# Block means of the normed input, one key/value projection a level, transposed keys by PE transposes

**Trace summary.** How to read it: one execution, slowest core, us unless ns; L and a number is a source line. 1 busy time by engine, 2 the same in 40 slices (tenths; PEclk the granted TensorE clock), 3 DMA queues, 4 the chain that set the end, 5 groups by cost and what they waited for, 6 DMA issues and landing times.

```text
span 899.1 us, 24216 instructions
## 1 busy us (share of the span) xinstructions
PE 615.4 (68%) x10274; PEld 453.5 (50%) x10274; DVE 625.2 (70%) x1248; ACT 381.1 (42%) x905; POOL 312.9 (35%) x324
## 2 busy tenths in 40 slices
PE   3899999799999999999987899864300000000776
PEld 1688888476767667766756454654000000000665
DVE  6277876266667666757718633459999999998776
ACT  2666766443333333433133112255655554453134
POOL 6466665100010011001030002203678887788200
PEclk9999999899999999999998799996555555555587
DMA  5100000000000000000000040000000000000001
GB/s 192 20 9 13 15 15 12 3 3 3 11 7 3 6 11 3 3 3 3 4 2 2 0 97 0 1 1 2 0 0 1 0 0 0 0 0 1 1 1 47
DMA packets 8076, 11.14 MB, mean 12 GB/s; under 512 B 1296, under 2 KB 5648, under 8 KB 7840
## 3 DMA queue, kind: packets, MB, share of 16 engines
q1 hardware_dynamic: 7968, 9.60, 4.1%
HBM read 6.41 MB, written 1.08 MB: 8 GB/s over the span
## 4 chain that ended last, share of the span: by engine, by line
PE 54%; DVE 18%; issue 17%; POOL 6%; ACT 4%; DMA 1%; SPq 0%; POOLq 0%; DVEq 0%; ACTq 0%
PE PS L591 8%; PE PS L462 6%; PE PS L564 4%; PE PS L357 4%; PE PS L345 4%; PE PS L331 3%; PE PS L736 3%; PE PS L583 2%; PE PS L469 2%; POOL arena L1173 2%; PE PS L464 2%; PE PS L749 2%; DVE arena L642 2%; PE PS L295 1%; PE PS L750 1%
## 5 line engine op out<-in xcount | busy, mean ns | idle before, releaser
L653 DVE TENSOR_TENSOR arena<-PS,C 128x512 f32<-128x512 f32 x160 | 102.7, 684 | 86.3 <-PE PS L564 86.3
L953 PE MATMUL PS<-arena 64*64 64x8 f32 x112 | 8.4, 256 | 196.7 <-DVE arena L1338 192.7
L1070 ACT ACTIVATE arena<-arena 128x128 f32<-128x128 f32 x256 | 81.8, 390 | 94.7 <-DVE arena L1294 94.7
L953 PEld LDWEIGHTS PS<-arena 64*64 64x64 f32 x112 | 7.1, 213 | 199.4 <-DVE arena L1306 194.2
L706 POOL TENSOR_TENSOR arena<-arena 128x256 f32<-128x256 f32 x16 | 11.7, 731 | 263.6 <-DVE arena L673 263.6
L591 PEld LDWEIGHTS PS<-arena 128*64 128x64 f32 x2560 | 86.1, 137 | 32.2 <-issue 18.1
L591 PE MATMUL PS<-arena 128*64 128x18 f32 x2560 | 92.5, 211 | 0.0
L1156 POOL TENSOR_TENSOR arena<-arena 128x1024 f32<-128x1024 f32 x32 | 75.1, 2348 | 42.1 <-DVE arena L1294 42.1
L419 POOL TENSOR_TENSOR arena<-arena 128x512 f32<-128x512 f32 x64 | 66.5, 1039 | 51.9 <-DVE arena L402 51.3
L393 DVE TENSOR_TENSOR arena<-PS,C 128x512 f32<-128x512 f32 x64 | 43.8, 686 | 22.8 <-PE PS L331 22.8
L564 PE MATMUL PS<-arena 32*64 32x256 f32 x1280 | 55.0, 399 | 2.8 <-ACT arena L518 2.0
(11 more groups left out here) (254 smaller groups left out, 1493.4 us busy)
## 6 DMA issues: line engine op xcount, KB each, us to landing
W<-wpack SPq DMA_DIRECT2D x1, 2532.5 KB, 10.9
arena<-arena SPq DMA_DIRECT2D x128, 16.0 KB
arena<-carry_in SPq DMA_DIRECT2D x4, 512.0 KB, 8.3
X<-x SPq DMA_DIRECT2D x4, 256.0 KB, 3.8
out<-X SPq DMA_DIRECT2D x4, 256.0 KB, 2.3
C<-cpack SPq DMA_DIRECT2D x1, 529.0 KB, 6.4
wk<-wkT SPq DMA_DIRECT2D x1, 64.0 KB, 10.8
wv<-wvT SPq DMA_DIRECT2D x1, 64.0 KB, 11.3
```

The lines of the kernel that those rows point to most:

```text
L653: e.tensor_tensor(AT[n % 4].rearrange("p (b h t) -> p b h t", b=2, h=4), PS[:, b0:b0 + 2, 0:256].rearrange("p b (h t) -> p b h t", h=4), t ...
L1070: e.activation(Ra[:, cols], Rs[(t - 1) % 4][:, cols], ACT.Copy, scale=alp[:, t, h:h + 1]).then_inc(l_Ra, 1)
```

**Old kernel.**

| what | us |
| --- | --- |
| median of 3 runs | 907.2 (900.61 to 911.05) |
| span of the profiled execution | 899.1 |
| busy: PE, DVE, ACT, POOL | 615.4, 625.2, 381.1, 312.9 |
| all masks of the linear stage (VectorE, 160) | 102.7 |
| all products with the values of the linear stage (PE, 2560 records) | 92.5 |
| all subtractions of the local stage (GpSimd, 64) | 66.5 |

**Reference program.**

```python
def causal_block_mean(x, block):
    prefix = jnp.cumsum(x, axis=2)
    start = idx // block * block
    ...
    return (prefix - prev) / lengths          # mean from the block's start up to the position
...
q, k, v = heads(x @ Wq.T), heads(x @ Wk.T), heads(x @ Wv.T)      # 16 heads of 8
local_out = local_attention(q, heads(x @ Wkl.T), heads(x @ Wvl.T), 64)
glob = chunked_causal_linear_attention(q, k, v)      # phi(x) = elu(x) + 1 on q and k
for lvl in range(4):
    block = 2 ** (lvl + 1)
    k_lvl = causal_block_mean(k, block) @ haar_Wk[lvl].T
    v_lvl = causal_block_mean(v, block) @ haar_Wv[lvl].T
    glob = glob + scale_w[lvl] * chunked_causal_linear_attention(q, k_lvl, v_lvl)
```

**Patch.** The block means are no longer taken of the projected keys and values by matmuls with constant matrices. GpSimd takes them of the normed input (`block_means`, nine operations for each quarter of the positions): two quarters during the local stage, two during the linear stage. One matmul for each level then gives keys and values of a tile together (`FILLS`, 256 columns), straight into the form by position; the transposed keys come from five TensorE transpositions after phi, and a ScalarE copy. The combined weights and the first tile's preparation move into the local stage, and the clearing of one value buffer ahead of it. `finish(j, 0)` moves behind the tile's last mask. The query buffers `qbd` shrink from 16 to 4 column blocks, and the constant matrices of means leave the constants' load.

```diff
-        qbd = [take(NH * SEG).rearrange("p (h t) -> p h t", h=NH) for _ in range(2)]
+        qbd = [take(4 * SEG).rearrange("p (h t) -> p h t", h=4) for _ in range(2)]
...
+        hm_ = take((LV - 1) * NB * T)
+        hm = hm_.rearrange("p (l t) -> p l t", l=LV - 1)
+        hsum = take(SEG)
+        ephi = take(LV * P)
+        wkv5 = sb("wkv5", [P, 2 * LV * P])
+        wkv = wkv5.rearrange("p (l a n) -> p l a n", l=LV, a=2)
...
-                                         qbd[(j // 4) % 2][r, 4 * (g + i) + hh, t0:t0 + CH],
+                                         qbd[(j // 4) % 2][r, hh, t0:t0 + CH],
...
-                if u < 4:
-                    keep_warm(e, 7, (8, 6, 6, 4)[u])
+                if u == 0:
+                    keep_warm(e, 7, 4)
+                    e.matmul(PS[:, 7, :], w("Wk"), w("HBk"), start=True, stop=True).then_inc(b_comb, 1)
+                elif u == 1:
+                    keep_warm(e, 5, 6)
+                elif u == 2:
+                    e.wait_ge(b_w5, 1)
+                    e.matmul(PS[:, 7, :], w("Wv"), w("HBv"), start=True, stop=True).then_inc(b_comb, 1)
                 turn(u)
                 if u >= 1:
                     values(u - 1)
+                if u >= NU - 3 and u < NU - 1:
+                    prep_pe(e, 0, u - (NU - 3))
...
                 e.tensor_tensor(s, s, rowmax[:, u % 4, :].rearrange("p (h o) -> p h o", o=1).to_broadcast([P, 4, P]),
                                 ALU.subtract).then_inc(c_sub, 1)
+                if u >= 8 and u % 2 == 0 and u // 2 - 4 < 2 * HM_STEPS:
+                    block_means(e, *divmod(u // 2 - 4, HM_STEPS))
...
+            def combined(i):
+                e.wait_ge(b_comb, i + 1)
+                e.activation(wkv[:, 1:LV, i, :], PS[:, 7, :].rearrange("p (l n) -> p l n", l=LV - 1), ACT.Copy).then_inc(b_w5, 1)
...
                     copy_back(u - 1)
+                if u in (1, 3):
+                    combined(u // 2)
+            prep_act(e, 0, 0)
             copy_back(NU - 1)
...
+            for i in range(1, 5):
+                prep_act(e, 0, i)
+        HM_STEPS = 9
+        def block_means(e, q, i):
+            done = HM_STEPS * q + i
+            if i == 0:
+                e.wait_ge(ln_hT, q + 1)
+            if done > 0:
+                e.wait_ge(hm_s, done)
+            pair = lambda a: a.rearrange("p (n two) -> p n two", two=2)
+            src = hslice(q)
+            if i == 0:
+                m = e.tensor_copy(pair(hsum)[:, :, 0], pair(src)[:, :, 0])
+            elif i == 1:
+                m = e.tensor_tensor(pair(hsum)[:, :, 1], pair(src)[:, :, 0], pair(src)[:, :, 1], ALU.add)
+            elif i % 2 == 0:
+                l = i // 2
+                m = e.tensor_tensor(hm[:, l - 1, q * SEG:(q + 1) * SEG].rearrange("p (n t) -> p n t", t=16),
+                                    hsum.rearrange("p (n t) -> p n t", t=16),
+                                    inv[:, l - 1:l, :].to_broadcast([P, SEG // 16, 16]), ALU.mult)
+            else:
+                half = 2 ** (i // 2)
+                blocks = hsum.rearrange("p (n t) -> p n t", t=2 * half)
+                m = e.tensor_tensor(blocks[:, :, half:], blocks[:, :, half:],
+                                    blocks[:, :, half - 1:half].to_broadcast([P, SEG // (2 * half), half]), ALU.add)
+            m.then_inc(hm_s, 1)
...
+        FILLS = ((0, 1), (2, 3), (4,))
+        def key_bank(j, i):
+            return PS[:, i % 2 if j == 0 else 7, :]
...
         def prep_pe(e, j, i):
+            bank = key_bank(j, i)
             if i == 0:
+                if j % 4 == 0:
+                    e.wait_ge(hm_s, HM_STEPS * (j // 4 + 1))
+                if j == 0:
+                    e.wait_ge(c_add, NU - 2)
+                else:
+                    e.wait_ge(d_kT, 2 * j)
+            elif j == 0 and i > 1:
+                e.wait_ge(d_v9, 2 * (i - 1))
+            elif j > 0 and i < 4:
+                e.wait_ge(d_v9, 6 * j + 2 * i)
+            elif j > 0:
+                e.wait_ge(d_kT, 2 * j + 1)
+            if i == 3:
+                e.wait_ge(d_phi, j + 1)
+            if i < 3:
+                for n, l in enumerate(FILLS[i]):
+                    tile = htile(j) if l == 0 else hm[:, l - 1, j * P:(j + 1) * P]
+                    m = e.matmul(bank[:, 256 * n:256 * n + 256], tile, wkv[:, l, :, :].rearrange("p a n -> p (a n)"),
+                                 start=True, stop=True, skip_group_check=True)
+            else:
+                for l in range(4) if i == 3 else (4,):
+                    m = e.transpose(bank[:, (l % 4) * P:(l % 4 + 1) * P], KF[j % 2][:, 1, l, :], ident)
+            m.then_inc(d_u, 1)
+        def prep_act(e, j, i):
+            bank = key_bank(j, i)
+            e.wait_ge(d_u, 5 * j + i + 1)
+            if i == 3:
+                e.activation(KF[j % 2][:, 0, 0:4, :].rearrange("p l n -> p (l n)"), bank, ACT.Copy).then_inc(d_kT, 1)
             elif i == 4:
+                e.activation(KF[j % 2][:, 0, 4, :], bank[:, 0:P], ACT.Copy).then_inc(d_kT, 1)
             else:
...
+                n, l0 = len(FILLS[i]), FILLS[i][0]
+                kv = bank[:, 0:256 * n].rearrange("p (l a n) -> p l a n", a=2, n=P)
+                if i == 0:
+                    if j < 2:
+                        e.wait_ge(v9_ones, j + 1)
+                    else:
+                        e.wait_ge(d_av, 10 * (j - 1))
                     if j > 0:
+                        e.wait_ge(d_phi, j)
+                e.activation(ephi[:, l0 * P:(l0 + n) * P].rearrange("p (l n) -> p l n", n=P), kv[:, :, 0, :], ACT.Exp)
+                e.activation(KF[j % 2][:, 1, l0:l0 + n, :], kv[:, :, 0, :], ACT.Relu).then_inc(d_e, 1)
+                for c in range(2):
+                    r = slice(CH * c, CH * c + CH)
+                    e.activation(V9[j % 2][r, c, l0:l0 + n, :].rearrange("p l (h e) -> p l h e", e=DE)[:, :, :, 0:DH],
+                                 kv[r, :, 1, :].rearrange("p l (h e) -> p l h e", e=DH), ACT.Copy).then_inc(d_v9, 1)
+        def prep_dve(e, j):
+            e.wait_ge(d_e, 3 * j + 3)
+            kf = KF[j % 2][:, 1, :, :].rearrange("p l n -> p (l n)")
+            e.scalar_tensor_tensor(kf, ephi, 1.0, kf, ALU.min, ALU.add).then_inc(d_phi, 1)
...
+            e.wait_ge(c_loc, NT)
+            e.wait_ge(c_PT, NU)
             for j in range(NT):
-                e.wait_ge(d_v9, 4 * (j + 1))
+                if j == 0:
+                    e.wait_ge(d_kT, 2)
+                    scores(0, 0)
                 state(j, 0)
                 for l in range(LV):
-                    if l < 4 and j + 1 < NT:
-                        prep_pe(e, j + 1, 3 + l)
-                    if l == 4 and j + 2 < NT:
-                        prep_pe(e, j + 2, 1)
+                    if l != 3 and j + 1 < NT:
+                        prep_pe(e, j + 1, l)
                     if l + 1 < LV:
                         scores(j, l + 1)
                     values(j, 2 * l)
-                    if l >= 3 and j + 2 < NT:
-                        prep_pe(e, j + 2, 2 * (l - 3))
+                    if l == 3 and j + 1 < NT:
+                        prep_pe(e, j + 1, 3)
                     if l + 1 == LV and j + 1 < NT:
-                        e.wait_ge(d_phi, 3 * (j + 2))
+                        e.wait_ge(d_kT, 2 * j + 4)
                         scores(j + 1, 0)
                     values(j, 2 * l + 1)
...
-            for i in range(3):
-                prep_dve(e, 0, i)
+            prep_dve(e, 0)
...
                 state(j, 0)
                 for s in range(2, 10):
                     mask(j, s)
-                    if s in (3, 5, 7) and j + 1 < NT:
-                        prep_dve(e, j + 1, (s - 3) // 2)
+                    if s == 7 and j + 1 < NT:
+                        prep_dve(e, j + 1)
                     if s == 5:
                         state(j, 1)
-                    if s == 7:
-                        finish(j, 0)
+                finish(j, 0)
                 if j + 1 < NT:
                     mask(j + 1, 0)
...
                 collect(j)
+                for i in range(2 * j, 2 * j + 2):
+                    if i < 2 * HM_STEPS:
+                        block_means(e, 2 + i // HM_STEPS, i % HM_STEPS)
...
+                    e.dma_start(qbd[s % 2][r, h % 4, :], qT[r, s * SEG:(s + 1) * SEG]).then_inc(c_qbd[s], 16)
...
-            local_pool(e)
-            e.wait_ge(c_loc, NT)
-            for par in range(2):
+            def clear_values(par):
                 e.memset(V9[par], 0.0).then_inc(v9_zero, 1)
-                if par == 0:
-                    e.memset(SB[:, 0, :, :], 0.0).then_inc(zeroed, 1)
                 e.wait_ge(v9_zero, par + 1)
                 e.tensor_copy(V9[par].rearrange("p c l (h e) -> p c (l h) e", e=DE)[:, :, :, DH],
                               cst("half").rearrange("p (c o) -> p c o", o=1).to_broadcast([P, 2, LV * NH]))\
                  .then_inc(v9_ones, 1)
+            clear_values(0)
```

(101 more changed lines are left out.)

**Predicted.** The prediction took TensorE to set the pace in the local and linear stages. Its terms, -48 + 13 - 6 + 3 + 1 = -37 us, gave about 870 us, range 848 to 892.

**After the run.** The kernel now needs 5.0% less time.

The changed kernel took 861.56 us (median of 4 runs, 855.27 to 862.41) against 903.9 us for the kernel before on the same chip: a ratio of 0.9502, interval 0.9461 to 0.9543. The two profiled executions have spans of 859.2 and 899.1 us, 39.9 us apart.

What follows compares the result with a forecast made beforehand.

Steps and rivals of the forecast that it cites:

- TensorE sets the pace in the linear stage: Linear stage: TensorE is busy for 245.52 of 250 us at full clock, VectorE for 168, so TensorE bounds it.
- TensorE's saving: Linear stage: about 3.0 us less TensorE work a tile, 48 us over 16 tiles.
- The work that goes away: Linear tile's old preparation of keys and values on TensorE, block-mean matmuls included: about 6.3 us a tile.
- The five projections: Linear tile's new 256-column matmuls for keys and values: half of 1.07 us each, 2.7 us together.
- the five transpositions: Linear tile's new key transpositions on TensorE: a quarter of 0.44 us each, 0.55 us together.
- The part of the saving that comes back as waits: Linear tile's edge, where TensorE has less filling work: 0.8 us a tile lost, 13 us in all.
- The charge: Linear tile's edge: both finish halves (one about 1.1 us) and the state (0.91) crowd VectorE, costing 0.8 us a tile.
- preparing the first tile early: Between local and linear stages, about 12 us: only clearing, phi, transpositions and copies stay, about 6 us saved.
- The local stage was charged 4 us: Local stage: about 3 us for projections less dropped warming matmuls, 1 us for GpSimd's block means.
- The strongest way to the other side: GpSimd steps hold up subtractions (18 us, local stage), tile edge costs about 3 us a tile: about 919 us; slower: 0.04.

**Why the prediction was right.**

The prediction was 870 us (848 to 892), faster; 861.56 us was measured. It said that TensorE sets the pace in the linear stage and that about 3 us of its work go away in each of 16 tiles, most of which is gained. That is the main cause of the measured outcome: of the 39.9 us between the two profiled spans, the linear stage gives 37.9. A tile went from 17.73 to 15.33 us, TensorE's busy time in it from 17.43 to 14.81. Two kernels in which only TensorE's work was changed show that it is this work and not the shorter hand-overs through ScalarE and VectorE. With ten meaningless 128-column matmuls a tile added to the changed kernel, its TensorE is busy 2.12 us longer and the tile takes 2.05 us longer (889.42 us in all, the linear stage 31.8 us longer). With eight block-mean matmuls a tile left out of the kernel before, and every ScalarE and VectorE operation kept, TensorE is busy 1.77 us less and the tile takes 1.32 us less (883.91 us in one run, against 903.6).

Point by point:

- TensorE's saving was put at 3.0 us a tile; 2.62 was measured. The sizes here are counted from the start of a group on TensorE to the start of the next. The work that goes away was right: forecast at 6.3 us, it takes 6.35. The five projections, costed at half a 512-column matmul each, 2.7 us together, were right too: two take 1.06 us, the one that stands alone 0.63, and the last two 1.06. The mis-sized piece was the five transpositions, costed at a quarter of a group of four each, 0.55 us. The four of them take 0.60 us and not 0.44, and the lone one 0.33 and not 0.11, so 0.93 together. They stand in short groups between matmuls of another shape, and there the first of a group costs more than its share of a long one.
- The part of the saving that comes back as waits was the larger miss: 0.8 us a tile were charged, 13 us in all, and TensorE's idle time in a tile rose from 0.30 to 0.52 us only. The two errors partly cancel, which is luck: a saving of 48 us less 13 of waits, 35, was forecast for the linear stage, and about 42 less 4 came, with 37.9 measured for the stage.
- The charge rested on both halves of the finish (the division of the results, in two halves on VectorE) meeting at the tile's edge. That step failed. With the first half put back to its old place the kernel took 858.68 us, within the scatter of the changed one, and a tile again 15.33 us. The half runs where VectorE waits 1.19 us for scores anyway. What does lead the chain at the edge is the second half and the state, which the change did not move.
- About 6 us were forecast from preparing the first tile early; 5.8 came (13.0 to 7.2 us between the stages).
- The local stage was charged 4 us and got 5.0 us longer. The forecast had 3 us for projections less the warming matmuls dropped, and 1 us for GpSimd. New in its chain are the two combined weights (1.71 and 1.05 us) and two projection groups of the first tile (1.06 us each); the warming matmuls dropped make up for some of it. Besides, the granted clock was 0.63 between 41 and 50 us (1.00 before), and the scores that take 1.03 us at full clock took 1.90. The block means on GpSimd cost hardly anything there: 18 steps raised its busy time by 15.4 us, while TensorE made 640 and 640 records between 60 and 90 and between 90 and 120 us, against 647 and 650. By this count, an estimate, 0.8 of these 60 us are lost.
- Not forecast: 3.6 us at the start, which come from the shorter clearing of the compact query buffers (with the long clearing put back the local stage starts at 41.7 us again), and a loss of 2.4 us behind the linear stage. There the first transpositions and the projection behind them are slow:

```profile
411.98 3.10 PE PS L1505 x64
415.08 1.68 PE PS L1710 x2
416.76 0.86 PE PS L1711 x2
```

In the kernel before, the same first two pieces took 2.28 and 1.06 us, which is 1.4 us less. The granted clock is 0.86 from 412 to 432 us, against 0.98 from 454.3 to 474 before. What TensorE did just ahead does not differ: the last product with the values, 20 warming matmuls (2.36 us), and then nothing for 2.36 us, before the change for 2.25. It does not come with the change each time: in the changed kernel with the long clearing, and in the one with the added matmuls, TensorE pauses for 2.37 and 2.36 us at this place, and the first piece takes 2.28 us. Nor does it explain the 2.4 us: with the finish in its old place the two pieces were just as slow (3.11 and 1.65 us), and yet the part behind the linear stage took 445.2 us, against 444.8 before the change and 447.2 in the changed kernel. The cause of both stays open.

The strongest way to the other side was that each block-mean step on GpSimd would hold its unit's subtraction, and that the crowded edge would eat the whole gain. The traces show neither: while GpSimd took the block means of the first half the local stage lost about 0.8 us, and TensorE waits only 0.22 us more in a tile.

The Trainium skill, "TensorE: Matmul & The Clock Gate", section "Back-to-back issue gap", says that in a stream of weight loads and matmuls the spacing is set by both, pipelined. The trace agrees so far that a group's cost depends on what stands ahead of it: the four transpositions took 0.60 us behind a product with the values and 0.45 us behind added 128-column matmuls. How much of this is due to the weight loads no run here shows.

**What to carry to other kernels.**

Where one engine is busy for 98% of a stage, what counts is its busy time, and other engines can take over work as long as they stay inside their own gaps. Here 97% of the TensorE work added to a tile came back as time, and 75% of the work left out of one, as other waits grew. Cost a new matmul by rows of the same shape in the same surroundings: a lone transposition took 0.33 us here and not the 0.11 of one in a group. Before charging for a VectorE operation moved to another place, look whether a wait for something else already stands there; here a group of 1.5 us moved for nothing, because the next scores came later still.

**What the runs showed of the hardware.**

Clearing SBUF on GpSimd held VectorE. In the kernel before, and in the changed kernel with the long clearing put back, a VectorE operation on four columns, which takes 0.17 us in the changed kernel, took 5.53 and 5.86 us and ended with GpSimd's clearing of 8192 columns (from 7.59 to 14.51 us). The row of the kernel before:

```profile
9.15 5.53 DVE L276 TENSOR_SCALAR sd<-mv 128x4 f32<-128x4 f32 x1
```

The next operation of this form started at 15.15 and 15.02 us, during a clearing of 512 columns (14.77 to 15.77 us), took 0.63 and 0.79 us and ended with it too. The four statistics operations ahead of the first, also on VectorE and during the same clearing, were not held (7.97 to 8.84 us in the kernel before, 0.87 for the four, as in the changed kernel). The Trainium skill, "SBUF — State Buffer", section "SBUF: two separate sides", describes the port pair that VectorE and GpSimd share as an exclusive lock, which the instruction that starts first holds to its end; its part "Who interferes with whom" counts `tensor_scalar` among the operations that may take the pair. Both traces agree, with 5.53 and 5.86 us of an operation that started 1.56 and 1.09 us behind the clearing; by which path the operation read and wrote they do not show.

TensorE's clock fell to half at the beginning of the local stage in the changed kernel (granted 0.50 between 42 and 45 us) and not in the kernel before (1.00). With the long clearing put back the stage starts at 41.7 us, as before the change, and the clock was still 0.50 between 45 and 50 us, so the start time alone does not explain it. Nor do the fewer warming matmuls (10 instead of 24 ahead of the first four units) make it fall: in the changed kernel it has fallen by 41 us, and the first of them stands at 42.53. What TensorE does just ahead is the same in both kernels: 64 score records take 1.62 us, and a pause of 0.93 us follows. The next 32 records then take 1.10 us before the change and 1.90 after it:

```profile
40.70 1.90 PE PS L339 x32
...
42.60 0.96 PE PS L303 x4
```

Of the six kernels run here, the four that have the change show the fall and the two without it do not. The cause stays open.
